# The gate of a hidden layer by ScalarE's silu in every tile of a fused attention and feed-forward kernel

## The edit

The gate of the first 12 tiles becomes one `Silu` of ScalarE from PSUM into `z`, in the place where tanh stood. The copy of y, the addition of one and GpSimd's product are gone, and with them three semaphores, the doubled clip and the halved scale. `Silu` is not in the table that holds `Exp`, so a load stands ahead of `Silu` and another ahead of the next `Exp`. TensorE's waits on `th_done` and `yrow_done` become waits on `z_done`.

```diff
-            def twice_silu(s):
-                pool.wait_ge(yrow_done, s + 1)
-                since(pool, zi_done, s)
-                pool.wait_ge(th1_done, s + 1)
-                pool.tensor_tensor(z[:], th[:], yrow[:], ALU.mult).then_inc(z_done, 1)
...
@@ GpSimd, one(i)
-                if live(y):
-                    twice_silu(y)
...
@@ TensorE, convolve
                     if s <= SILU:
-                        pe.wait_ge(th_done, s)
-                        pe.wait_ge(yrow_done, min(s, SILU))
+                        pe.wait_ge(z_done, s)
...
@@ TensorE, one(i)
                 if live(s) and i < LAST:
-                    pe.wait_ge(th_done, y + 1)
+                    pe.wait_ge(z_done, y + 1)
                     keep_warm(WARM_ROWS, warm_y)
...
             def silu(y):
                 act.wait_ge(y_done, 2 * y + 2 - max(y - NT + 4, 0))
                 since(act, taps_turned, y - NT + 4)
-                act.wait_ge(z_done, SILU)
-                since(act, zi_done, y - 1)
+                since(act, zi_done, y if y < SILU else y - 1)
                 act.activation(z_of(y)[:], y_ps(y), ACT.Silu).then_inc(z_done, 1)
...
@@ ScalarE, one(i)
-                if live(y):
-                    copy_y(y)
                 if live(r):
                     normalise_x(r)
                 if live(y):
-                    half_tanh(y)
+                    silu(y)
                 if live(t):
                     copy_exT(t, 0)
-                if live(y):
-                    tanh_and_one(y)
                 if live(r):
                     quantise_x(r)
...
@@ ScalarE, last iteration
-            copy_y(NT - 5)
             normalise_x(LAST - 2)
-            half_tanh(NT - 5)
+            silu(NT - 5)
             copy_exT(LAST - 1, 0)
             exps(LAST, 0)
...
             quantise_x(LAST - 2)
-            tanh_and_one(NT - 5)
             copy_xiT(LAST - 2)
```

More of the change, by code:

```diff
@@ L296, in gated_block @@
         head_pair = [sem(f"head_pair{q}") for q in range(3)]
-        th_done = sem("th_done")
-        th1_done = sem("th1_done")
-        yrow_done = sem("yrow_done")
         z_done = sem("z_done")
@@ L499, in scale_in @@
                 if t == 0:
-                    pool.wait_ge(gates_done, 3)
+                    pool.wait_ge(gates_done, 2)
                 pool.tensor_scalar(dq1[:], amax1[:], CLIP, wmean[:, 0:1], ALU.max, ALU.mult).then_inc(dq_done, 1)
@@ L505, in scale_mid @@
                 pool.wait_ge(amax_done[1], s + 1)
-                clip = 2.0 * CLIP if s < SILU else CLIP
-                pool.tensor_scalar(ramax2[:], amax2[:], clip, 1.0 / 127.0, ALU.max, ALU.mult).then_inc(ramax_done[1], 1)
+                pool.tensor_scalar(ramax2[:], amax2[:], CLIP, 1.0 / 127.0, ALU.max, ALU.mult).then_inc(ramax_done[1], 1)
                 pool.wait_ge(ramax_done[1], s + 1)
@@ L510, in scale_mid @@
                 since(pool, [h2_scaled, res_done][s - 4 >= ADDED], s - 3)
-                col = 1 if s < SILU else 2
-                pool.tensor_scalar(dq2[:, s % 4:s % 4 + 1], amax2[:], clip, wmean[:, col:col + 1], ALU.max,
+                pool.tensor_scalar(dq2[:, s % 4:s % 4 + 1], amax2[:], CLIP, wmean[:, 2:3], ALU.max,
                                    ALU.mult).then_inc(dq2_done, 1)
@@ L1053, in quantise_x @@
                 act.activation(xi[:], xn[:], ACT.Copy, bias=ROUND16, scale=qscale1[:, 0:1]).then_inc(xi_done, 1)
[L1055 to L1058, removed]
             def silu(y):
@@ L1277, in gate_scale @@
                                       ALU.mult).then_inc(gates_done, 1)
-                    dve.wait_ge(gates_done, 2)
-                    dve.tensor_scalar(wmean[:, 1:2], wmean[:, 2:3], 0.5, None, ALU.mult).then_inc(gates_done, 1)
-                dve.wait_ge(gates_done, 2 * k + 1)
+                dve.wait_ge(gates_done, k + 1)
             def row_max(t, g):
```

## The program it belongs to

```python
probs = softmax(einsum('bhqd,bhkd->bhqk', qh, kh))
rank = argsort(argsort(-attention_weight))
probs = probs * (rank < 32)                      # top 32 of 154 keys, from fside
probs = probs / (sum(probs) + 1e-5)
out = layernorm(einsum('bhqk,bhkd->bhqd', probs, vh)) * gamma + beta
x = x + tanh(g_xattn[0]) * out

h = bit_linear(layernorm(x), w1)                 # rows rounded to 8 bits, ternary weights
h = depthwise_conv1d(h)                          # three taps along the rows
h = silu(h)
x = x + tanh(g_ffn[0]) * bit_linear(h, w2)
```

## The kernel as it stood

| what | value |
|---|---|
| time, median of 3 runs | 370.14 us (369.68 to 371.44) |
| profiled execution, own time | 370.8 us |
| its span | 369.0 us |
| VectorE (DVE) busy | 341.7 us, 93% |
| TensorE (PE) busy | 314.8 us, 85% |
| ScalarE (ACT) busy | 281.2 us, 76% |
| GpSimd (POOL) busy | 268.6 us, 73% |
| chain that ended last, by engine | DVE 71%, PE 7%, issue 5%, ACT 5%, POOL 5% |
| GpSimd's product into z | 12 of 2.36 us, 28.3 us |

### Its profile

One profiled execution on the slowest core, in us unless ns is written; L12 is line 12 of the kernel. 1 busy time (PEld: TensorE's weight loads), 2 busy tenths in 40 slices (PEclk: granted clock), 3 DMA queues, 4 the chain that ended last, 5 costly groups with the idle time before them and its releaser, 6 DMA issues.

```text
span 369.0 us, 8704 instructions
## 1 busy us (share of the span) xinstructions
PE 314.8 (85%) x2489; PEld 276.1 (75%) x2489; DVE 341.7 (93%) x1719; ACT 281.2 (76%) x692; POOL 268.6 (73%) x528
## 2 busy tenths in 40 slices
PE   7598788879999899898989899899899898699865
PEld 6497577768787787787878777788788786598853
DVE  4999999999999999999999999999999999956951
ACT  3875888897899797979797979889797979422661
POOL 7287287848888787878878788888787887745630
PEclk9879699999999999999999999999999999957985
DMA  7862202020110202020303020120202000000010
GB/s 225 235 211 66 70 0 71 0 68 4 36 36 5 67 16 68 17 70 2 85 0 85 1 77 9 24 63 17 71 14 70 17 1 1 3 14 16 2 43 29
DMA packets 26750, 17.60 MB, mean 48 GB/s; under 512 B 3608, under 2 KB 26700, under 8 KB 26703
## 3 DMA queue, kind: packets, MB, share of 16 engines
q1 hardware_dynamic: 26703, 17.05, 16.8%
HBM read 14.95 MB, written 2.10 MB: 46 GB/s over the span
## 4 chain that ended last, share of the span: by engine, by line
DVE 71%; PE 7%; issue 5%; ACT 5%; POOL 5%; POOLq 0%; DVEq 0%; ACTq 0%
DVE wk L1302 32%; DVE top L1296 24%; DVE negmax L1286 5%; DVE amax L1366 4%; PE ps_a L761 2%; ACT ex L1007 1%; PE ps_o L724 1%; DVE amax L1361 1%; PE ps_o L797 1%; DVE yrow L1458 1%; DVE yrow L1461 1%; DVE rden L1320 1%; POOL rstd L420 1%; PE ps_b L832 1%; POOL hid L448 1%
## 5 line engine op out<-in xcount | busy, mean ns | idle before, releaser
L1302 DVE MATCH_REPLACE8 wk<-top,wk 128x154 f32<-128x154 f32 x384 | 111.3, 304 | 0.0
L1296 DVE MAX8 top<-wk 128x8 f32<-128x154 f32 x384 | 88.9, 305 | 0.0
L761 PEld LDWEIGHTS ps_a<-diag,hid 128*128 128x128 f32 x648 | 79.5, 197 | 0.9
L761 PE MATMUL ps_a<-diag,hid 128*128 128x128 f32 x648 | 79.7, 280 | 0.0
L1007 ACT ACTIVATE ex<-ps_s,negmax 128x154 f32<-128x154 f32 x128 | 47.5, 385 | 1.3 <-DVE negmax L1286 1.3
L687 PE MATMUL ps_s<-kbd,qT 128*128 128x308 f32 x128 | 41.5, 448 | 6.1 <-ACT ex L1007 3.8
L1302 DVE MATCH_REPLACE8 wk<-top,wt 128x154 f32<-128x154 f32 x128 | 37.1, 304 | 0.0
L646 PE MATMUL ps_o<-ident 128*128 128x128 f32 x274 | 35.9, 280 | 0.0
L704 PE MATMUL ps_b<-ident,ex 128*128 128x128 f32 x124 | 19.4, 279 | 19.4 <-issue 8.4
L440 POOL TENSOR_TENSOR ex<-ex,keep 128x512 f32<-128x512 f32 x30 | 35.0, 1166 | 0.0
L1296 DVE MAX8 top<-wt 128x8 f32<-128x154 f32 x128 | 30.0, 305 | 5.3 <-DMA wt<-in_fside_Bx8xSxS_dram 5.3
(11 more groups left out here) (183 smaller groups left out, 755.0 us busy)
## 6 DMA issues: line engine op xcount, KB each, us to landing
wt<-in_fside_Bx8xSxS_dram SPq DMA_DIRECT2D x15, 616.0 KB, 4.3
out_dram<-res SPq DMA_DIRECT2D x16, 128.0 KB, 1.7
xs<-in_x_dram SPq DMA_DIRECT2D x1, 1536.0 KB, 8.9
hid<-in_L_ffn_w_dram SPq DMA_DIRECT2D x1, 1024.0 KB, 6.5
hid<-in_L_ffn_w_dram SPq DMA_DIRECT2D x2, 512.0 KB, 8.0
wt<-in_fside_Bx8xSxS_dram SPq DMA_DIRECT2D x4, 154.0 KB, 3.1
xs<-in_x_dram SPq DMA_DIRECT2D x2, 256.0 KB, 4.0
ctx_main<-in_ctx_dram SPq DMA_DIRECT2D x1, 256.0 KB
```

The costliest lines, as they stand in the source:

```text
L761: mm = pe.matmul(y[:, c * P:c * P + P], hid[:, c, col + k:col + k + P], diag[:, c, k], start=False, stop=(k == 2 and c == 4 * n + 3))
L1296: step(dve.max(top8[:, h], src[:, u, h]))
L1302: ins = dve.match_replace(wk[:, u, h], top8[:, h], src[:, u, h], KNOCKED)
```

## On the chip

Change in run time: +3.2%.

The changed kernel takes 381.26 us (median of 4 runs, 379.98 to 382.36) against 369.91 us of the kernel before in the same session (367.74 to 371.44): 11.35 us more, a ratio of 1.0321 with a 95% interval of 1.0271 to 1.0372. The profiled execution spans 380.2 us, 11.2 us more than before.

A forecast was written before the change was run, and what follows sets the result against it. VectorE was taken to bound the steady stage, busy for 19.43 of 19.50 us. 370.1 + 5.5 (steady tiles) + 1 (last tile) = 376.6 us, 8 times in 10 between 370.3 and 381.5 us.

The forecast's parts named there:

- That the removed work brings nothing: Steady stage: GpSimd's product and ScalarE's copy and addition lie beside VectorE's path, so removing them shortens nothing by itself.
- The sum on ScalarE: Steady tile: loads +2.56 us, addition gives back 1.05, copy almost nothing; lateness 1.5 to 2.6 us against 1.67 us slack.
- The forecast range of 0 to 0.9 us per tile: Steady tiles: loss per tile left after ScalarE's lateness of 1.5 to 2.6 us meets 1.67 us of slack; likeliest 0.5.
- the term for the steady tiles: Steady stage: ScalarE's lateness beyond its slack costs likeliest 0.5 us per tile, over 11 tiles 5.5 us.
- The last tile: Last tile: both loads delay scores VectorE reads without a wait, up to 2.5 us, of which 1 may return; 1 us added.
- The shorter collision with GpSimd: Last tile: a shorter collision of VectorE's last keep with GpSimd may return 1 us of the loads' delay.
- The strongest way to no loss: Steady stage and tail: lateness stays at 1.5 us, VectorE never waits, GpSimd's freed 2.36 us recovers the tail's delay; 370.3 us.
- The price of a load: ScalarE's list, ahead of silu and ahead of the next exponentials: each table load takes 1.28 us, two per tile.

## Looking back

### Why the prediction was right in direction and too small

The main cause: ScalarE's two table loads per tile (24 more, 1.28 us each) delay the exponentials that TensorE's next scores wait for, until VectorE, which bounds the kernel, has no lead left; TensorE's clock, which falls in some of the waits, then turns this into lost time. With the loads taken away (tanh as the gate) and all else changed, the kernel took 370.11 us, against 370.5 us before and 381.26 us after. With 22 of the 24 added loads kept, all but those of the last tile, and TensorE's wait filled with matmuls without use, so that its clock stayed up, it took 371.79 us.

**That the removed work brings nothing: right.** The forecast was that the copy, the addition and GpSimd's product lie beside VectorE's path. With tanh as the gate, so without them and without the loads, the time was 1.0002 of that before.

**The sum on ScalarE: right in mechanism.** It set 2.56 us of loads against 1.05 us saved and 1.67 us of slack, and said that the copy of y would give back nothing, since the normalisation waits for GpSimd's shift. The trace after has that wait, 0.99 us, both slacks gone, and ScalarE's round at 19.92 us against VectorE's 19.89 us. The forecast range of 0 to 0.9 us per tile should have been read at its lower end: where TensorE's clock was held up by five matmuls without use, nine steady tiles took 179.55 us against 179.04 us before, 0.06 us per tile. The loads themselves just fit.

**The step that failed: the term for the steady tiles, "likeliest 0.5, over 11 tiles 5.5 us", was to come from ScalarE's lateness, tile by tile, and TensorE's clock had no place in it.** The 11 tiles cost 7.4 us (1.88 for the first two, 5.52 for the nine behind them). Of the nine, 5.0 us came back when the wait ahead of the scores was filled with matmuls without use. TensorE idles 1.55 us there for the late exponentials; in four of the nine tiles, and once more at the head of the last tile, the granted clock was 0.50 behind that wait, the four matmuls took 2.42 in place of 1.30 us, and VectorE waited 1.0 us for them and about 0.2 us again in two of the next tiles. In the first two tiles VectorE waited 0.47 us for scores at the full clock, and 1.22 us for an attention output behind another wait of TensorE (1.97 us, for a copy held back by a load), where the clock was at 0.74; in a run with the same instructions up to there it stayed at 1.00, and that wait of VectorE was not there. Steps of one us in some tiles and none in the others are the mark of the clock; lateness that grows would show in every tile. The two causes need one another: with the first load moved into ScalarE's idle time, the clock fell as often (mean 0.93 over the steady tiles), but the exponentials led VectorE's attention output by 2.05 in place of 0.67 us (3.47 us before the change), and the nine tiles took 179.22 us, the kernel 372.38 us.

The two levels are those that the Trainium skill, page "TensorE: Matmul & The Clock Gate", Part 1, names: 1.2 GHz as the state of rest and 2.4 GHz lifted by activity. The trace agrees, with 0.50 and 1.00 as the granted clock of the two stretches.

**The last tile: mis-sized, and in part by the same step.** It was put at 2.5 us less a return of 1, rounded to +1, all of it from the tile's own two loads. It cost 4.0 us, and with a tail 1.4 us shorter the two came to +2.6. VectorE waited for scores three times in this tile. TensorE's rows, then VectorE's:

```profile
308.42 2.42 PE L673 MATMUL ps_s<-kbd,qT 128*128 128x308 f32 x4 [1.55 <-ACT ex L992]
...
311.05 4.41 PE L746 MATMUL ps_a<-diag,hid 128*128 128x128 f32 x24
...
315.97 2.84 PE L746 MATMUL ps_a<-diag,hid 128*128 128x128 f32 x24
```

```profile
310.87 0.80 DVE L1248 TENSOR_REDUCE negmax<-ps_s 128x4 f32<-128x616 f32 x1 [0.99 <-PE ps_s L673]
...
319.89 0.80 DVE L1248 TENSOR_REDUCE negmax<-ps_s 128x4 f32<-128x616 f32 x1 [1.86 <-PE ps_s L673]
...
325.96 0.80 DVE L1248 TENSOR_REDUCE negmax<-ps_s 128x4 f32<-128x616 f32 x1 [0.88 <-PE ps_s L673]
```

The first two waits, 2.85 us together, come ahead of anything that the tile's own loads delay: the clock had fallen at 308.42 us, and a group of 24 matmuls took 4.41 us where the next like it took 2.84. Only the third wait, 0.88 us, is the one that was forecast. ScalarE's rows ahead of it show both loads, with silu and one copy between them:

```profile
318.75 1.28 ACT L1044 ACT_TABLE_LOAD   x1
320.04 1.02 ACT L1044 ACTIVATE z<-ps_a 128x1024 f32<-128x1024 f32 x1
320.96 0.70 ACT L998 ACTIVATE exT<-ps_b 128x640 f32<-128x640 f32 x1
321.68 1.28 ACT L992 ACT_TABLE_LOAD   x1
322.97 0.39 ACT L992 ACTIVATE ex<-ps_s,negmax 128x154 f32<-128x154 f32 x1
```

Where the clock stayed up ahead of these loads, they cost more than forecast: in two kernels with TensorE's steady wait filled, the last tile took 22.97 us with its loads and 17.42 us without, and VectorE's wait behind them was 3.79 us, as the scores there took 2.42 us. So the costs of the clock and of the loads do not simply add up in this tile. The shorter collision with GpSimd that was to return 1 us did not come: VectorE's product of the last exponentials with the mask started at 331.63 us, while GpSimd's product into `hid` ran from 331.25 to 333.59 us, and took 2.08 us (1.87 us before), as GpSimd's product had been delayed by the same exponentials.

**The strongest way to no loss** was that the lateness stays below the slack and VectorE never waits in the steady stage. It is nearly what happened once the clock was held and the last tile had no loads: 371.79 us, ratio 1.0063, with 22 of the added loads still there. In the kernel as changed it failed through the clock. The other half of that sentence, that GpSimd's freed 2.36 us takes back the tail's delay, was not borne out: the last tile alone lost 4.0 us, and the tail's 1.4 us are not shown to come from GpSimd, since the tail took 49.86 us, less still, in the kernel before with loads added and GpSimd's product kept.

The price of a load, 1.28 us, was right. The Trainium skill, page "ScalarE: Activation LUTs", section "What ACT_TABLE_LOAD costs", gives about 1283 ns, and the trace has 1283 ns. The same section adds a drain of about 1380 ns; here the trace differs, as the normalisation ended at 215.68 us and silu started at 217.00 us, 1.32 us with the load in it. The measurement decides.

### What to carry to other kernels

On an engine that goes through a fixed list, new work is free up to its waits with slack, here 1.67 us per tile; when those are used up, ask what waits behind it at the end of the list. Where that is TensorE, count the longer idle time twice: as delay, and as a chance that the clock falls and the next matmuls take nearly twice as long (2.42 in place of 1.30 us here). A table load is best put where its engine waits anyway: the same 24 loads cost 11.35 us ahead of the work that needs them, and about 2 us with the first of each pair in an idle stretch, where the tail happened to be 3.3 us shorter than before.

### What the runs showed of the hardware

TensorE's clock did not fall in every tile after the same wait. With 1.55 us of idle time in each of 11 tiles, 5 saw the granted clock at 0.50 and 6 at 1.00; with the wait cut to 0.44 us by matmuls without use, it was 1.00 in all 11. A wait of 1.97 us ahead of the first of these tiles, with the same instructions up to there, was followed by a granted clock of 1.00 in one execution and, from 94 to 98 us, by 0.74, 0.66 and 0.82 in three others. In the kernel before, without such a wait, the clock stood at 1.00 through the steady stage.

A ScalarE function of one column moves a table load to another place in the list: load and function took 1.28 and 0.20 us, and copies and normalisations ran behind it without another load until the next exponential.
